# Down projection of a quantized feed-forward block: six native float32 matmuls a tile in place of eighteen on rounded parts

### What is the reference?

```python
def fp4_quant_dequant(x):        # blocks of 16 along the last dimension
    scale = jnp.maximum(jnp.max(jnp.abs(xb), axis=-1, keepdims=True) / 6.0, 1e-12)
    idx = jnp.searchsorted(_MID, jnp.abs(xb / scale))
    return (_GRID[idx] * jnp.sign(xn) * scale).reshape(shape)

def fp4_linear(x, w):
    return jnp.einsum('bsk,nk->bsn', fp4_quant_dequant(x), fp4_quant_dequant(w))

# x: (4, 2048, 256); linear attention with 16 heads, feed-forward width 704
h = _layernorm(x) * (1 + ca) + sa
x = x + ga * linear_attention(h, mask, Wq, bq, Wk, bk, Wv, bv, Wo, bo)
h = _layernorm(x) * (1 + cb) + sb
gate, up = fp4_linear(h, w_gate), fp4_linear(h, w_up)
x = x + gb * fp4_linear(silu(gate) * up, w_down)
```

### Which lines change?

The quantized down weights and the transposed quantized activations are each kept once, as float32, and multiplied natively: one matmul for each of the six chunks. The low parts of both, their subtractions on VectorE (six for the weights, two a tile for the activations) and their semaphores are gone; ScalarE's copies out of PSUM stay, with float32 as their output type. The activations get a buffer of their own, which before lay in the attention's hTH and hTL. Waits for a low part become waits for ScalarE's copy.

```diff
@@ -71,7 +71,6 @@
 STATS_IN, RSTD_IN, NORM_IN = {-1: 2, 0: 3}, {0: 2, 1: 3}, {3: 2, 8: 3}
 WEIGHT_JOBS = [job for s in sorted(WEIGHT_JOBS_IN) for job in WEIGHT_JOBS_IN[s]]
 GU_JOBS = sum(job[0] == "gu" for job in WEIGHT_JOBS)
-WD_JOBS = len(WEIGHT_JOBS) - GU_JOBS
 
 
 def blocks(ap):
@@ -140,7 +139,7 @@
 
         X = sb("X", [P, OWN, D])
         guH, guL = (sb(n, [P, DC, 2 * FF], F32R) for n in ("guH", "guL"))
-        wdH, wdL = (sb(n, [P, FC, D], F32R) for n in ("wdH", "wdL"))
+        wd = sb("wd", [P, FC, D])
         sb_row, cb_row = sb("sb_row", [P, D]), sb("cb_row", [P, D])
         rstd1, nmr1 = sb("rstd1", [P, OWN]), sb("nmr1", [P, OWN])
         ident = sb("ident", [P, P])
@@ -215,8 +214,7 @@
         ha, hs = sb("f_ha", [P, 2, FC * P]), sb("f_hs", [P, FF])
         y_sb = sb("f_y_sb", [P, D])
 
-        hqTH, hqTL = (x[:].rearrange("p a c n -> p (a c n)")[:, 0:2 * FC * P].rearrange("p (a f n) -> p a f n", a=2, f=FC)
-                      for x in (hTH, hTL))
+        hqT = sb("f_hqT", [P, 2, FC, P])
         xmax, xsc, xnsc, xr = (sb(n, [P, 4, NX]) for n in ("f_xmax", "f_xsc", "f_xnsc", "f_xr"))
         hmax, hsc, hnsc, hr = (sb(n, [P, 4, NH]) for n in ("f_hmax", "f_hsc", "f_hnsc", "f_hr"))
 
@@ -241,7 +239,7 @@
         names = """consts zeroed silu_ready bqk_ready onecol_ready mod_full mod_ready kvb_ready
             kvbH_ready kvb_step kvb_parts_ready gain_full gain_step gain_ready rows_full rows_ready gabo_step gabo_ready kvH_ready kvL_ready
             qH_ready qL_ready wo_ready absmax_ready scale_ready nsc_ready rcp_ready v_ready a_ready s_ready q_ready wq_ready
-            weights_full weightsH_ready guL_ready wdL_ready""".split()
+            weights_full weightsH_ready guL_ready""".split()
         W = {n: sem("w_" + n) for n in names}
         names = """bn_ready stats_ready ve_ready rstd_ready nmr_ready xn_ready xT_ready hTH_ready hTL_ready
             kvproj_ready vpast_ready kpast_ready qk_ready negative_ready exp_ready phi_ready high_ready low_ready
@@ -250,7 +248,7 @@
             x1_ready bn1_ready mv1_ready var1_ready rstd1_ready nmr1_ready""".split()
         S = {n: sem("att_" + n) for n in names}
         names = """xn xc h2 xmax xsc xnsc xr xv xa xs xqn xq xT xTH xTL gu sg h hmax hsc hnsc hr hv ha hs hqn hq hTa hTb
-            hqTHa hqTHb hqTLa hqTLb y ysb out last_out pad""".split()
+            hqTa hqTb y ysb out last_out pad""".split()
         F = {n: sem("f_" + n + "_ready") for n in names}
         stored = sem("stored")
 
@@ -494,7 +492,7 @@
                 if s >= FFN_SLOT - FFN_LEAD:
                     if s == FFN_SLOT - FFN_LEAD:
                         pool.wait_ge(W["guL_ready"], GU_JOBS)
-                        pool.wait_ge(W["wdL_ready"], WD_JOBS)
+                        pool.wait_ge(W["weightsH_ready"], len(WEIGHT_JOBS))
                     feed_forward(s - FFN_SLOT)
 
 
@@ -552,7 +550,7 @@
                     last = nc.scalar.activation(gu_whole[:, lo % FF:lo % FF + w], b[:, 0:w], ACT.Copy)
                 else:
                     for rows_, col, k in parts:
-                        last = nc.scalar.activation(wdH[0:rows_, k, :], b[0:rows_, col:col + D], ACT.Copy)
+                        last = nc.scalar.activation(wd[0:rows_, k, :], b[0:rows_, col:col + D], ACT.Copy)
                 last.then_inc(W["weightsH_ready"], 1)
 
             def norm(g):
@@ -671,9 +669,9 @@
                     p, b = T % 2, hTb_ps[T % 2]
                     act.wait_ge(F["hTa"], T - 1)
                     after(act, F["y"], T - 3)
-                    nc.scalar.activation(hqTH[:, p, 0:FA, :].rearrange("p c n -> p (c n)"), hTa_ps, ACT.Copy).then_inc(F["hqTHa"], 1)
+                    nc.scalar.activation(hqT[:, p, 0:FA, :].rearrange("p c n -> p (c n)"), hTa_ps, ACT.Copy).then_inc(F["hqTa"], 1)
                     act.wait_ge(F["hTb"], T - 1)
-                    nc.scalar.activation(hqTH[:, p, FA:FC, :].rearrange("p c n -> p (c n)"), b, ACT.Copy).then_inc(F["hqTHb"], 1)
+                    nc.scalar.activation(hqT[:, p, FA:FC, :].rearrange("p c n -> p (c n)"), b, ACT.Copy).then_inc(F["hqTb"], 1)
                 if there(2):
                     act.wait_ge(F["xv"], T + 3)
                     after(act, F["xq"], T + 1)
@@ -720,7 +718,7 @@
                 if s >= FFN_SLOT - FFN_LEAD:
                     if s == FFN_SLOT - FFN_LEAD:
                         act.wait_ge(W["guL_ready"], GU_JOBS)
-                        act.wait_ge(W["wdL_ready"], WD_JOBS)
+                        act.wait_ge(W["weightsH_ready"], len(WEIGHT_JOBS))
                     feed_forward(s - FFN_SLOT)
 
 
@@ -764,7 +762,7 @@
 
             def weight_job(job):
                 n = WEIGHT_JOBS.index(job[1:])
-                b = take(BANK[job], (W["weightsH_ready"], n + 1) if n < GU_JOBS else (W["wdL_ready"], n - GU_JOBS + 1))
+                b = take(BANK[job], (W["weightsH_ready"], n + 1))
                 if job[1] == "wd":
                     pe.wait_ge(W["wq_ready"], FC + DC if job[2] == 0 else UNITS)
                     for k in range(2):
@@ -955,11 +953,11 @@
                             take(bank, None)
                     if T == 0:
                         pe.wait_ge(W["guL_ready"], GU_JOBS)
-                        pe.wait_ge(W["wdL_ready"], WD_JOBS)
+                        pe.wait_ge(W["weightsH_ready"], len(WEIGHT_JOBS))
                     pe.wait_ge(F["xTL"], T + 1)
                     for piece in (0, 2, 1):
                         if piece == 1:
-                            after(pe, F["hqTLb"], T - 1)
+                            after(pe, F["hqTb"], T - 1)
                         lo = 512 * piece
                         w = min(512, 2 * FF - lo)
                         products = [(x, g, kc) for kc in range(DC) for x, g in ((xqTH, guH), (xqTH, guL), (xqTL, guH))]
@@ -980,22 +978,20 @@
                     p = T % 2
                     if T == 2:
                         take(7, None)
-                    pe.wait_ge(F["hqTLa"], T - 1)
+                    pe.wait_ge(F["hqTa"], T - 1)
                     after(pe, F["ysb"], T - 2)
-                    products = [(a, w, f) for f in range(FC) for a, w in ((hqTH, wdH), (hqTH, wdL), (hqTL, wdH))]
-                    for n, (a, w, f) in enumerate(products):
+                    for f in range(FC):
                         rows = P if f < FC - 1 else FL
-                        if f == FA and a is hqTH and w is wdH:
-                            pe.wait_ge(F["hqTLb"], T - 1)
-                        last = nc.tensor.matmul(y_ps, a[0:rows, p, f, :], w[0:rows, f, :],
-                                                start=(n == 0), stop=(n == len(products) - 1))
+                        if f == FA:
+                            pe.wait_ge(F["hqTb"], T - 1)
+                        last = nc.tensor.matmul(y_ps, hqT[0:rows, p, f, :], wd[0:rows, f, :], start=(f == 0), stop=(f == FC - 1))
                     last.then_inc(F["y"], 1)
                 if there(-1):
                     p = (T - 1) % 2
                     if T == 1:
                         pe.wait_ge(F["pad"], 1)
                     pe.wait_ge(F["hq"], made(T - 1, 0))
-                    after(pe, F["hqTLb"], T - 1)
+                    after(pe, F["hqTb"], T - 1)
                     if T == 1:
                         take(6, None)
                     for f in range(FA):
@@ -1102,14 +1098,6 @@
                 dve.wait_ge(W["s_ready"], k + 1)
                 nc.vector.scalar_tensor_tensor(out=qa[:, k % 2, 0:w], in0=qa[:, k % 2, 0:w], scalar=ROUND_C,
                                                in1=qs[:, 0:w], op0=ALU.max, op1=ALU.subtract).then_inc(W["q_ready"], 1)
-
-            def weights_low(job):
-                n = WEIGHT_JOBS.index(job)
-                b = work("weights", *job)
-                dve.wait_ge(W["weightsH_ready"], n + 1)
-                for rows, col, k in weight_parts(job)[1]:
-                    last = nc.vector.tensor_tensor(wdL[0:rows, k, :], b[0:rows, col:col + D], wdH[0:rows, k, :], ALU.subtract)
-                last.then_inc(W["wdL_ready"], 1)
 
             def stats(g):
                 dve.wait_ge(in_x[g], 16)
@@ -1237,14 +1225,6 @@
 
                     dve.wait_ge(F["y"], T - 2)
                     nc.vector.tensor_tensor(X[:, T - 3, :], y_ps, X[:, T - 3, :], ALU.add).then_inc(F["last_out"], 1)
-                if there(-2):
-                    p, b = T % 2, hTb_ps[T % 2]
-                    dve.wait_ge(F["hqTHa"], T - 1)
-                    nc.vector.tensor_tensor(hqTL[:, p, 0:FA, :].rearrange("p c n -> p (c n)"), hTa_ps,
-                                            hqTH[:, p, 0:FA, :].rearrange("p c n -> p (c n)"), ALU.subtract).then_inc(F["hqTLa"], 1)
-                    dve.wait_ge(F["hqTHb"], T - 1)
-                    nc.vector.tensor_tensor(hqTL[:, p, FA:FC, :].rearrange("p c n -> p (c n)"), b,
```

(6 more changed lines are left out.)

### What does the profiler show before the change?

One profiled execution on the slowest core, in us unless ns is written; L12 is line 12 of the kernel. 1 busy time (PEld: TensorE's weight loads), 2 busy tenths in 40 slices (PEclk: granted clock), 3 DMA queues, 4 the chain that ended last, 5 costly groups with the idle time before them and its releaser, 6 DMA issues.

```text
span 225.5 us, 3677 instructions; the slowest of 8 cores (212.8 to 225.5 us)
## 1 busy us (share of the span) xinstructions
PE 192.7 (85%) x1272; PEld 159.2 (71%) x1272; DVE 165.0 (73%) x364; ACT 113.7 (50%) x225; POOL 128.3 (57%) x183
## 2 busy tenths in 40 slices
PE   0559998839997939998999999888896999999965
PEld 0536865528896627777988888766695888889854
DVE  1668799995778997158287697669795798866782
ACT  3567848917779535346276434532443345244240
POOL 4344566873434881700217288657889988755470
PEclk9999999988885675688888888886886888888889
DMA  6989700000000000000000000000000000000001
GB/s 167 274 279 305 240 7 0 4 0 0 0 3 0 0 3 0 0 1 3 1 3 0 3 0 3 0 0 0 4 0 1 23 26 0 23 23 3 25 23 47
DMA packets 6678, 8.44 MB, mean 37 GB/s; under 512 B 514, under 2 KB 5506, under 8 KB 6660
## 3 DMA queue, kind: packets, MB, share of 16 engines
q1 hardware_dynamic: 6240, 7.67, 11.1%
q10 hardware_dynamic: 420, 0.54, 0.8%
HBM read 7.16 MB, written 1.05 MB: 36 GB/s over the span
## 4 chain that ended last, share of the span: by engine, by line
PE 58%; DVE 18%; POOL 7%; ACT 6%; issue 5%; DMA 5%; SPq 0%; POOLq 0%; ACTq 0%; DVEq 0%
PE banks L967 15%; PE banks L823 6%; PE banks L990 6%; DMA phiT<-x_first 5%; PE banks L876 4%; PE banks L853 4%; PE banks L867 4%; PE banks L940 4%; PE banks L800 3%; PE banks L833 3%; DVE qs L1100 3%; PE banks L899 2%; DVE qa L1103 2%; PE banks L885 2%; DVE sclr L1092 1%
## 5 line engine op out<-in xcount | busy, mean ns | idle before, releaser
L413 POOL TENSOR_SCALAR_AFFINE_SELECT sT<-sT 128x1024 f32<-128x1024 f32 x8 | 9.1, 1135 | 29.9 <-ACT sT L638 29.9
L967 PE MATMUL banks<-guH,f_xqTH 128*128 128x512 f32 (+1 forms) x48 | 21.5, 447 | 0.7 <-DVE f_xqTL L1290 0.7
L967 PE MATMUL banks<-guL,f_xqTH 128*128 128x512 f32 (+1 forms) x48 | 20.6, 429 | 0.0
L967 PE MATMUL banks<-guH,f_xqTL 128*128 128x512 f32 (+1 forms) x48 | 20.5, 426 | 0.0
L990 PE MATMUL banks<-wdH,hTH 128*128 128x256 f32 (+1 forms) x48 | 16.1, 336 | 0.8 <-DVE hTL L1243 0.8
L690 ACT ACTIVATE f_h<-banks 128x704 f32<-128x704 f32 x8 | 6.1, 759 | 20.5 <-PE banks L967 20.5
L467 POOL TENSOR_TENSOR f_hv<-f_h,f_hr 128x704 f32<-128x704 f32 (+2 forms) x10 | 11.5, 1149 | 8.6 <-DVE f_hr L1299 8.6
L1142 DVE SCALAR_TENSOR_TENSOR phiT<-banks,bqk,ex 128x512 f32<-128x512 f32 x8 | 6.0, 751 | 12.4 <-ACT ex L604 12.4
L396 POOL TENSOR_TENSOR guL<-gu_whole,guH 128x512 fp32r<-128x512 f32 (+1 forms) x8 | 9.2, 1157 | 10.2 <-ACT gu_whole L552 10.2
L454 POOL TENSOR_TENSOR f_ha<-f_ha,f_hnsc 128x704 f32<-128x704 f32 (+2 forms) x10 | 11.8, 1183 | 4.9 <-DVE f_ha L1279 4.5
L990 PE MATMUL banks<-wdH,hTL 128*128 128x256 f32 (+1 forms) x48 | 14.4, 300 | 0.0
(11 more groups left out here) (187 smaller groups left out, 659.5 us busy)
## 6 DMA issues: line engine op xcount, KB each, us to landing
phiT<-x_first SPq DMA_DIRECT2D x2, 512.0 KB, 7.4
X<-x_own SPq DMA_DIRECT2D x2, 512.0 KB, 13.9
wmod_sb<-wmod SPq DMA_DIRECT2D x1, 1024.0 KB, 14.4
out<-X SPq DMA_DIRECT2D x8, 128.0 KB, 1.7
raw_d<-w_down SPq DMA_DIRECT2D x1, 704.0 KB, 12.0
raw_gu<-w_gate SPq DMA_DIRECT2D x1, 640.0 KB, 10.3
raw_gu<-w_up SPq DMA_DIRECT2D x1, 640.0 KB, 11.2
wmod_sb<-wmod SPq DMA_DIRECT2D x1, 512.0 KB, 6.5
```

The costliest lines, as they stand in the source:

```text
L413: nc.gpsimd.affine_select(out=b, in_=b, compare_op=ALU.is_ge, fill=0.0, base=0, pattern=[[0, HPC], [1, P]], channel_multiplier=-1).then_in ...
L967: last = nc.tensor.matmul(banks[:, 3 * p + piece, 0:w], x[:, p, kc, :], g[:, kc, lo:lo + w], start=(n == 0), stop=(n == len(products) - 1))
```

### How long did it take before?

| quantity | value |
|---|---|
| time before, median of 3 | 218.22 us (217.68 to 218.7) |
| span of the profiled execution, slowest core (core 5) | 225.5 us |
| spans of all cores in that execution | 212.8 to 225.5 us |
| granted clock, median of cores 0 to 3 / 4 to 7 | 0.936 / 0.881 |
| core 0: span, granted clock | 215.7 us, 0.937 |
| busy on core 5: PE / DVE / ACT / POOL | 192.7 / 165.0 / 113.7 / 128.3 us |
| eighteen products, line 990, on core 5 | 16.1 + 14.4 + 14.4 us and the 64-row forms among them |

### What was predicted before the run?

Feed-forward tiles bound first by GpSimd (about 8.5 us a period), later by TensorE; +1.0 - 0.5 - 0.5 is about nothing, so 218.2 us, range 216.0 to 220.3 us; chances 0.32 faster, 0.40 same, 0.28 slower.

### Did it help?

Run time went up by 0.55%.

The changed kernel takes 219.3 us (median of 20 runs), the kernel before 218.04 us (median of 20). In two of the 20 runs after, one half of the chip ran slower than the other; without them the times are 217.68 to 220.17 us, and the ratio is 1.0055, 95% interval 1.0036 to 1.0074: slower by 1.2 us, a small loss that is clear of the noise.

A forecast was written before the change was run, and what follows sets the result against it.

The forecast's parts named there:

- +1.0 us for dearer products on TensorE: Feed-forward tiles paced by TensorE: native down projection costs 0.32 us more a tile, paid by about three tiles, +1.0 us.
- -0.5 us at the end: Last tile: two VectorE subtractions go; counted 0.5 us, not 0.96 us, because a needed ScalarE piece ends only at 204.87 us.
- -0.5 us in the middle: GpSimd-paced tiles: VectorE's results come sooner, guessed 0.2 us a tile, 0.5 us in all with the weights' six dropped subtractions.
- at the end the native products change nothing: Last down projection: six native products take 2.64 us against 2.70 us now, gaps included, so no change.
- 0.44 us a product: Native product price from the attention output product: 0.88 us for two; six make 2.64 us against 2.32 us for eighteen rounded.
- ScalarE's piece of f_ha: Last tile: the ScalarE piece that the next VectorE step needs, ending at 204.87 us, limits the relief to 0.5 us.

### Why was the prediction wrong?

The prediction was 218.2 us, no change: +1.0 us for dearer products on TensorE, -0.5 us at the end and -0.5 us in the middle, both from the subtractions that VectorE no longer does. The middle is the stretch from the gate activation of tile 0 to that of tile 7, the end runs from there to the last addition. The median is 219.3 us against 218.04 us. The time lies in the stated range, but the kernel is slower, and the loss is clear of the noise.

**Main cause: native products are dearer for TensorE, and the periods that TensorE paces pay for it.** Six native products with 256 columns took 2.79 us, eighteen of the rounded type 2.32 us. From the gate activation of tile 0 to that of tile 7 core 0 needed 57.75 us after and 56.67 us before, 1.08 us more. With only tiles 3 and 4 set to eighteen rounded products (on the high parts alone, so that only the time is of use) and all else as changed, the kernel took 217.42 us, 0.998 of the kernel before (0.9952 to 1.0008). So these two tiles of eight hold the loss; the new buffers, the moved waits and VectorE's load do not.

**The step that failed: the price of the native products, too small in the middle and left out at the end.** The prediction had +1.0 us, three tiles at 0.32 us, and said that at the end the native products change nothing. With the activations' two subtractions put back, so that TensorE's products are the main difference from the kernel before, the price shows by itself: the middle took 58.1 us in most cores, 1.4 us more than before, and the end 12.54 us, 0.36 us more. Together that is 1.8 us and not 1.0 us. Three tiles pay in these cores, as forecast; in the cores with one fall of the clock in the middle two do (56.7 us against 55.8 us). At the end the prediction held six products at 2.64 us against the 2.70 us that the last eighteen took; like for like, from the first product to the last addition, it was 2.73 us before and 3.09 us with native products and the subtractions in place.

**Why the tile was mis-sized: the chunk of 64 rows.** The prediction took 0.44 us a product, from a pair of the attention output projection, and this holds for the five full chunks. Core 0 after, four rows: all twelve instructions of one down projection, the tenth of them, the two of the last chunk, and the transposes behind them:

```profile
194.55 2.95 PE L987 MATMUL banks<-wd,f_hqT 128*128 128x256 f32 x12
...
196.49 0.38 PE L987 MATMUL banks<-wd,f_hqT 128*128 128x256 f32 x1
...
196.80 0.70 PE L987 MATMUL banks<-wd,f_hqT 64*128 64x256 f32 x2
197.43 0.44 PE L998 MATMUL banks<-ident,f_ha 128*128 128x128 f32 x2
```

The starts of the full ones are (196.49 - 194.55) / 9 = 0.216 us apart, so 0.43 us a product and 2.16 us for five. The last chunk, with half the rows, took 197.43 - 196.80 = 0.63 us. In the kernel before, core 0, three rounded products of a full chunk took 0.36 us and those of the last chunk 0.55 us:

```profile
194.90 0.28 PE L990 MATMUL banks<-wdH,hTL 128*128 128x256 f32 x1
...
195.26 0.28 PE L990 MATMUL banks<-wdH,hTL 128*128 128x256 f32 x1
195.47 0.38 PE L990 MATMUL banks<-wdH,hTH 64*128 64x256 f32 x1
...
196.02 0.33 PE L1002 MATMUL banks<-ident,f_ha 128*128 128x128 f32 x1
```

So each chunk got dearer by about 0.08 us, and six of them by 0.47 us. The prediction gave every native chunk the time of a full one and compared this with a measured total in which the short chunk had its own. The Trainium skill, page "FP8 and Floating Point Precision", section "TensorE Precision Notes", says that true float32 takes 4 passes through the array. An estimate from that rule, with one pass for a rounded product, is 6 x 4 passes against 18, a ratio of 1.33; the rows here give 2.79 / 2.32 = 1.20, and the measurement decides.

**The relief in the middle: forecast without a row, near in size only by luck.** The prediction gave VectorE's lighter load 0.5 us in the tiles that GpSimd paces. Against the kernel before there was nothing to gain: GpSimd ran its own work back to back (8.51 us from one f_ha multiplication to the next after, 8.52 us before), and with rounded products and the subtractions gone the middle took 56.7 us, as before. The relief counts only once the products are native: with the subtractions put back beside them, GpSimd waited 0.62 us for VectorE's f_xa in one of these tiles, a wait that neither the kernel before nor the changed one has there, and the middle took 58.1 us and not 57.7 us. So it gave back 0.4 us of the new price in the cores that pay three times, and nothing in the others.

**The end: the relief was as forecast, the new price took most of it.** With the subtractions put back the end took 12.54 us, without them 12.02 us: 0.52 us, where the prediction had 0.5 us. The price of 0.36 us stands against it, and core 0 gained only 0.17 us (12.18 to 12.01 us). The forecast took the relief from ScalarE's piece of f_ha, which ended 4.08 us after the last gate activation. That piece moved too: after the change it ended at 4.55 us, because TensorE's native products stand ahead of the transposes that ScalarE copies first. It is not the limit: with rounded products and no subtractions it ended at 4.03 us, and GpSimd's first f_ha multiplication started at 6.42 us, after the change at 6.44 us and before at 6.54 us. GpSimd took over. Its addition to X and VectorE's f_hs step, core 0 before, then core 0 after:

```profile
205.43 0.74 POOL L430 TENSOR_TENSOR X<-f_y_sb,X 128x256 f32<-128x256 f32 x1
205.45 1.13 DVE L1272 SCALAR_TENSOR_TENSOR f_hs<-f_ha,f_hv 128x384 f32<-128x384 f32 x1
```

```profile
206.78 0.56 DVE L1252 SCALAR_TENSOR_TENSOR f_hs<-f_ha,f_hv 128x384 f32<-128x384 f32 x1 [0.71 <-ACT f_ha L683]
206.84 1.08 POOL L428 TENSOR_TENSOR X<-f_y_sb,X 128x256 f32<-128x256 f32 x1
```

The two steps overlap in both kernels, and the one that started later is the longer: f_hs with 1.13 us before, the addition with 1.08 us after. The Trainium skill, page "GPSIMD Engine Reference", section "Key points", says that GpSimd shares its SBUF interfaces with VectorE and contends with VectorE instructions that have two SBUF inputs; f_hs is one, and the trace agrees with these durations. With GpSimd's addition moved behind, the multiplication f_ha started 0.56 us earlier, though that move brought a wait of its own and the kernel took 220.92 us.

**What the prediction did not have: TensorE's clock at the end.** Before, four of six undisturbed cores ran part of the last stretch at 1.2 GHz and took 13.35 us for it, two kept 2.4 GHz and took 12.18 us. (Undisturbed leaves out the two cores that ran the whole profiled execution at a granted clock below 0.83.) After, all eight kept 2.4 GHz and took 12.02 us. With eighteen rounded products and no subtractions TensorE waited 1.66 us in one place, the clock fell in all eight cores, and the kernel took 218.66 us, 1.0052 of before (1.0031 to 1.0072), although it did less. With native products in the last three tiles of the same kernel (and in tiles 0 to 2) the clock stayed up in all eight: there TensorE was busy 1.76 us of a 3.00 us window near the end, in the other kernel 0.91 us. So 1.3 us were gained at the end in some cores. They were the ones with the shorter middle, in which the clock falls once and not twice: 68.7 us after for both stretches against 69.1 us before, while the other kind, with two falls, went from 68.8 to 69.8 us, and the slowest core of the profile after is of that kind.

**The sum.** In the cores whose clock falls twice in the middle the price is 1.4 us in the middle and 0.36 us at the end, the relief 0.4 and 0.52 us: about +0.9 us, against +1.3 us between the medians, with an interval of 0.8 to 1.6 us. The forecast had +1.0, 0, -0.5 and -0.5 us. Part of the rest is that the slowest core counts: over the undisturbed executions on record (22 of the kernel before, 18 of the changed one, from two series) the mean span of all cores went from 214.35 to 215.12 us, by 0.8 us, and that of the slowest core from 216.13 to 217.48 us, by 1.35 us; the two kinds of cores had moved apart. What decides which kind a core is was not tried and stays open; nor is it shown why in the kernel before two cores kept their clock at the end with waits of 0.81 and 0.61 us while four did not.

### What carries over to other kernels?

Fewer matmul instructions are not less TensorE work: take the cost of each form from the distance between starts, short chunks by rows of their own, and charge it in every period which that engine paces, the end included. Work taken off an engine is worth only the waits that another engine has on it in a row; if the engine that paces runs its own work back to back, the relief is worth nothing until another change opens such a wait. A kernel whose metric is the slowest core can gain on some cores and still lose, so compare the stages core by core, with the granted clock beside them.

### What did the runs show of the hardware?

- At 2.4 GHz a native float32 product with 128 rows and 256 columns cost 0.43 us (two instructions, 0.216 us apart), a product of the rounded type 0.12 us: one native for 3.6 rounded ones. The chunk with 64 rows was not cheaper: 0.63 us native, 0.55 us as three rounded products.
- Less work did not make the kernel faster: with the subtractions gone and rounded products it took 1.0052 of the kernel before. TensorE was busy 0.91 of 3.00 us near the end, its clock fell to 1.2 GHz, and the end took 12.84 us, against 12.02 us with dearer products that kept it at 2.4 GHz.
- A VectorE step with two SBUF inputs and a GpSimd addition that overlapped took 0.56 and 1.08 us with VectorE's step 0.06 us ahead, and 1.13 and 0.74 us with the addition 0.02 us ahead.
